# An attention and expert kernel: steps placed anew inside a software pipeline, and matmuls of zeros in TensorE's first gap

## The chip, the cores and the metric

The kernel runs on one core of a Trainium2 chip. The metric is device time in microseconds, 965.12 us as the median of three runs (964.37 to 965.25). The engines are named as in the profile: PE is TensorE's matmuls and PEld its weight loads, DVE is VectorE, ACT is ScalarE, POOL is GpSimd, and SP is SyncE, which here only issues DMAs.

## The reference, cut to what matters

The input x has 32 batches of 256 rows of 128 numbers. The block is attention with 16 heads of depth 8, followed by a mixture of 8 experts of which each row takes 2, and a shared expert.

```python
x = x + attn(layernorm(x))       # q, k, v, softmax(q k^T / sqrt(8)) v, then @ wo + bo
n = layernorm(x)
p = softmax(n @ router_w.T); w, e = top_k(p, 2); w = w / w.sum()
out = sum over the 2 experts of  w * (relu(n @ w_fc[e].T) ** 2) @ w_proj[e].T
x = x + out + (relu(n @ shared_fc.T) ** 2) @ shared_proj.T
```

Everything is float32. The kernel keeps that precision for the scores by splitting q and k into three bf16 parts each and taking six products of parts as 48 rows of one bf16 contraction.

## The kernel before, in words

The attention stage is a software pipeline over steps t = -3 to 33, one batch entering per step. Each step walks through the 16 heads h = 0 to 15, and every engine has its own list of what it does at each head; what an engine does within a step is in the order written, and semaphores tie the engines together. In step t:

- PE computes the scores of batch t, head by head (scores, L643), into three PSUM banks in turn, and the transposed scores of batch t-2 (scoresT, L666). Each waits for the bank to be free: scores for the row maximum of three heads ago (L1050), scoresT for the exp of two heads ago. Before the first head of a batch PE waits until that batch's q and k stacks are loaded (`stacked`).
- DVE takes the row maximum of each head of batch t (row_max, L1050), a reduction over a 128x512 bank, and splits the sixteen maxima into three bf16 parts in the next step (split_max).
- ACT takes the exp of the transposed scores of batch t-2 (L877), and PE multiplies them with v (pv, L677), four heads per group n, in two halves k. ACT copies the sums (o_copy, L884), PE turns them (oT, L689), DVE divides by the denominators, PE turns the result (concT, L705) and multiplies with wo (project_o, L712), and DVE adds x (residual, L1085) and takes statistics (stats_out, L1031, mean_variance, L1038).
- For the batches ahead, POOL normalises x (normalise_in), PE turns it (xnT, L617), ACT copies it, and PE computes q and k of batch t+2 (L624, L625) and v of batch t+1 (L632).
- q and k of batch t+2 are split in four links: ACT q_hi (L863), DVE qk_left (L1045), ACT qk_mid (L916), POOL qk_lo (L563). Then SP stores the parts to DRAM with six DMAs (L431, L434) and, in its next step, loads them back in stacked form with four (L413). These are what the first score of that batch waits for.
- For batch t-4 the router: POOL normalise_out, PE xn2T (L697) and route (L723). Every four steps there is a group of 30 small DVE operations (links) that choose experts and slots, and a count on PE. POOL scatters rows to their slots by four indirect DMAs per batch (scatter, L544), for batch t-10.

After step 33 the expert stage takes over: 55 chunks of 512 rows are multiplied with expert weights, and the results are gathered and summed. The change doesn't touch it.

In the order before, the PE work that is not scores or pv stands ahead of the scores of its head. qk_left stands at head 13 and qk_mid at head 14 of the step that computes q and k; second-layernorm means come behind head 15; POOL goes scatter, normalise_in, qk_lo, normalise_out. SP's step is: stack loads of batch t+1, the load of x, the maxima's DMAs of batch t-1, the stores of batch t+2.

Of the kernel before, what the change touches and what calls it, by code (L numbers as in the profile page):

```python
# [5 lines left out]
BF16 = mybir.dt.bfloat16  # L6
# [17 lines left out]
def wait(eng, sem, value):  # L24
    if value > 0:
        eng.wait_ge(sem, value)


def build(nc, x, wq, wk, wv, wo, bo, router_w, w_fc, w_proj, shared_fc, shared_proj, out):
# [15 lines left out]
    U = 4  # L45
# [57 lines left out]
    with ExitStack() as ctx:  # L103
# [394 lines left out]
        def _(pool):  # L498
# [49 lines left out]
            def normalise_in(b):  # L548
                if not 0 <= b < B:
                    return  # L550
                wait(pool, mv1_ready, b + 1)
                wait(pool, xn1_ready, b)
                wait(pool, xnT_done, b - 1)
                normalise(mv1, centred1, rstd1, xn1[:, b % 2, :, :], x_in[:, b % XR, :, :],
                          rstd1_steps, b).then_inc(xn1_ready, 1)
                pool.tensor_tensor(x_in[:, b % XR, :, :], x_in[:, b % XR, :, :],
                                   bo_sb[:, :].unsqueeze(1).broadcast_to([P, QB, D]), ALU.add).then_inc(xb_ready, 1)

            def qk_lo(b):
                if not 0 <= b < B:  # L560
                    return
                wait(pool, qk_mid_ready, b + 1)
                pool.tensor_tensor(qk_parts[:, b % 2, 2, :, :], qk_rest[:, :, :],  # L563
                                   qk_parts[:, b % 2, 1, :, :], ALU.subtract).then_inc(qk_lo_ready, 1)
# [41 lines left out]
        def _(pe):  # L606
            pe.wait_ge(consts_ready, 4)
            pe.wait_ge(consts_loaded, 16 * 6)
            pe.wait_ge(vpad_ready, 2)
            pe.wait_ge(route_ready, 10)  # L610

            def xnT_use(t):
                b = t + 2
# [113 lines left out]
            def count(g):  # L727
# [10 lines left out]
                                     skip_group_check=True)  # L738
                last.then_inc(counts_done, 1)

            def step(t):
                on = {d: 0 <= t + d < B for d in (2, 1, 0, -1, -2, -3, -4)}
                for h in range(H):
                    if h == 0 and on[2]:
                        xnT_use(t)
                    if h == 3 and on[1]:
                        project_v(t)
                    if h == 12 and on[2]:
                        project_qk(t)
                    if h == 5 and on[-1]:  # L750
                        maxT(t)
                    if h == 7 and on[-4]:
                        xn2T_use(t)
                    if h == 8 and on[-3]:
                        concT_use(t)
                    if h == 10 and on[-3]:
                        project_o(t)
                    if on[0]:
                        scores_free(t, h)
                    if on[-2]:  # L760
                        scoresT_free(t - 2, h)
                    for q in range(QB):
                        if on[0]:
                            scores(t, h, q)
                        if on[-2]:
                            scoresT(t - 2, h, q)
                    for k in range(QB):
                        if h == 1 + k and on[-3]:
                            pv(t - 3, G - 1, k)
                        if h - k in (5, 9, 13) and on[-2]:  # L770
                            pv(t - 2, (h - k) // 4 - 1, k)
                    if h == 10 and on[-4]:
                        route(t)
                    if h == 10 and t % U == 1 and 0 <= (t - 9) // U < GROUPS:
                        count((t - 9) // U)
                    if h == 4 and on[-3]:
                        oT(t - 3)

            def turn_rows(j):
                wait(pe, rows_loaded[j % V], 16 * (j // V + 1))  # L780
# [71 lines left out]
        def _(act):  # L852
# [94 lines left out]
            def step(t):  # L947
                on = {d: 0 <= t + d < B for d in (2, 1, 0, -1, -2, -3, -4)}
                if t == 1:
                    act.wait_ge(shared_loaded, 32)  # L950
                    act.activation(sfc_parts[:, 0, :], fc_sb[:, :], ACT.Copy).then_inc(sfc_hi_ready, 1)
                for h in range(H):
                    if h == 0 and on[2]:
                        xnT_copy(t)
                    if h == 3 and on[1]:
                        v_copy(t)
                    if h == 3 and on[-3]:
                        o_copy(t - 3, OG - 1)
                    if h == 5 and on[-1]:
                        mT_copy(t)  # L960
                    if h == 11 and t % U == 1 and 0 <= (t - 9) // U < GROUPS:
                        counts_copy((t - 9) // U)
                    if h == 11 and on[-4]:
                        logits_copy(t)
                    if h == 11 and on[-2]:
                        o_copy(t - 2, 0)
                    if h == 7 and on[-4]:
                        xn2T_copy(t)
                    if h == 8 and on[-3]:
                        concT_copy(t)  # L970
                    if h == 12 and on[2]:
                        q_hi(t)
# [39 lines left out]
        def _(dve):  # L1012
# [236 lines left out]
                                  ALU.mult).then_inc(y_kept, 1)  # L1249

            def step(t):
                on = {d: 0 <= t + d < B for d in (3, 2, 0, -1, -3)}
                if t == 1:
                    route_constants()
                    dve.wait_ge(sfc_hi_ready, 1)
                    dve.tensor_tensor(sfc_parts[:, 1, :], fc_sb[:, :], sfc_parts[:, 0, :],
                                      ALU.subtract).then_inc(sfc_ready, 1)
                for h in range(H):
                    for g, n in links_at(t, h):
                        link(g, n)  # L1260
                    if h < 4 and on[-1]:
                        split_max(t, h)
                    if h == 5 and on[-3]:
                        reciprocals(t - 3)
                    if h == 6 and on[-3]:
                        normalise(t - 3)
                    if h == 13 and on[2]:
                        qk_left(t)
                    if h == 10 and on[3]:
                        stats_in(t + 3)  # L1270
                    if h == 11 and on[3]:
                        mean_variance(stats1, stats1_done, mv1, mv1_ready, xn1_ready, t + 3)
                    if h == 11 and on[-3]:
                        residual(t - 3)
                    if h == 12 and on[-3]:
                        stats_out(t - 3)
                    if on[0]:
                        row_max(t, h)
                if on[-3]:
                    mean_variance(stats2, stats2_done, mv2, mv2_ready, xn2_ready, t - 3)  # L1280

            for t in range(FIRST, DRAIN):
                step(t)
# [89 lines left out]
```

## Time and profile before

| | |
|---|---|
| median of three runs | 965.12 us |
| the profiled execution | 964.48 us |
| its span | 962.8 us |
| mean granted clock of PE | 0.946 |
| PE busy | 882.2 us (92%) |
| PE weight loads | 571.1 us |
| DVE busy | 740.9 us (77%) |
| ACT busy | 579.8 us (60%) |
| POOL busy | 510.1 us (53%) |

Busy time is the time in which an engine executes; a wait on a semaphore is not in it. The granted clock is that of TensorE as a share of 2.4 GHz: 1.00 is 2.4 GHz and 0.50 is 1.2 GHz. Attention steps run from the start to about 545 us, the experts from there to the end.

### The profile page before, as it was taken

How to read it: one execution, taken by the hardware profiler on the slowest of the kernel's cores; microseconds unless marked ns; L12 is line 12 of the kernel's file. 1: busy time of each engine (PE TensorE's matmuls, PEld its weight loads, DVE VectorE, ACT ScalarE, POOL GpSimd, SP SyncE). 2: the span in 40 equal slices, each digit the busy share in tenths (PEclk: the TensorE clock that was granted, in tenths of full speed). 3: DMA queues.
4: the chain of work that ended last, by engine and by line, in shares of the span. 5: the costliest groups of instructions: out<-in, count | busy, mean ns of one | idle time of the engine just before them, and what ended most of it. 6: DMA issues, size and time to landing. Idle time of an engine off the chain costs nothing.

```text
span 962.8 us, 22324 instructions
## 1 busy us (share of the span) xinstructions
PE 882.2 (92%) x7696; PEld 571.1 (59%) x7696; DVE 740.9 (77%) x1786; ACT 579.8 (60%) x1164; POOL 510.1 (53%) x657
## 2 busy tenths in 40 slices
PE   2789999999898999999989988999999999999995
PEld 1334444444443444444434347799999999999985
DVE  2779989899998898989998437777777777777673
ACT  2157877687776777867777643345555454545541
POOL 5132433466665665656653426505555555555497
PEclk9569999899999999999999769899999999999998
DMA  5646354545454545453542002525555554554286
GB/s 124 140 91 146 98 121 106 125 117 137 120 133 118 136 121 133 116 138 101 147 109 63 26 12 75 172 66 166 156 156 169 146 173 147 166 150 143 65 276 218
DMA packets 108692, 123.28 MB, mean 128 GB/s; under 512 B 13798, under 2 KB 81510, under 8 KB 108582
## 3 DMA queue, kind: packets, MB, share of 16 engines
q1 hardware_dynamic: 99494, 102.70, 40.6%
q0 software_dynamic: 9088, 19.15, 6.4%
q8 instruction: 64, 1.05, 0.5%
q14 instruction: 46, 0.38, 0.1%
HBM read 69.91 MB, written 51.00 MB: 126 GB/s over the span
## 4 chain that ended last, share of the span: by engine, by line
PE 70%; DVE 12%; issue 5%; POOL 5%; ACT 4%; DMA 2%; SPq 1%; POOLq 0%; DVEq 0%
PE ps_o L677 13%; PE ps_s L643 11%; PE ps_s L801 10%; DVE neg_max L1050 6%; PE ps_st L817 6%; PE ps_o L817 5%; PE ps_turn L817 5%; PE ps_st L801 3%; PE ps_turn L689 2%; PE ps_shared L632 2%; POOL row_place L598 2%; PE ps_shared L712 2%; DVE qk_place L1045 2%; PE ps_shared L783 2%; PE ps_o L723 2%
## 5 line engine op out<-in xcount | busy, mean ns | idle before, releaser
L1050 DVE TENSOR_REDUCE neg_max<-ps_s 128x2 f32<-128x512 f32 x512 | 342.1, 684 | 62.6 <-PE ps_s L643 57.3
L877 ACT ACTIVATE prob_place<-ps_st 128x512 f32<-128x512 f32 x512 | 293.4, 600 | 68.7 <-PE ps_st L666 64.8
L643 PE MATMUL ps_s<-k_place,place 48*128 48x256 bf16 x1024 | 192.0, 286 | 36.7 <-DVE neg_max L1050 20.4
L589 POOL DMA_INDIRECT pair_rows<-x_place,mark_row x156 | 149.7, 960 | 140.9 <-DVE mark_row L1237 76.9
L666 PE MATMUL ps_st<-place,k_place 51*128 51x256 bf16 x1024 | 190.6, 283 | 2.4 <-ACT prob_place L877 2.4
L677 PE MATMUL ps_o<-prob_place,v_aug 128*32 128x256 f32 x2048 | 174.0, 414 | 0.7 <-ACT prob_place L877 0.7
L945 ACT ACTIVATE k_place<-prob_place 128x512 f32<-128x512 f32 x148 | 93.2, 631 | 124.4 <-DVE prob_place L1220 116.1
L643 PEld LDWEIGHTS ps_s<-k_place,place 48*128 48x128 bf16 x1024 | 63.9, 96 | 154.0 <-DVE neg_max L1050 96.0
L544 POOL DMA_INDIRECT slot_rows<-row_place,choice_row x128 | 126.0, 984 | 38.6 <-issue 31.8
L1220 DVE TENSOR_SCALAR prob_place<-ps_s 128x512 f32<-128x512 f32 x165 | 113.5, 691 | 10.2 <-PE ps_s L801 5.4
L527 POOL TENSOR_TENSOR rstd<-mv,eps_sb 128x2 f32<-128x2 f32 x64 | 12.7, 198 | 199.3 <-DVE mv L1038 196.1
L801 PE MATMUL ps_s<-xT_parts,fc_parts 128*128 128x512 f32 x351 | 90.2, 401 | 0.0
L945 ACT ACTIVATE prob_place<-prob_place 128x512 f32<-128x512 f32 x72 | 45.4, 631 | 58.5 <-DVE prob_place L1220 54.1
L677 PEld LDWEIGHTS ps_o<-prob_place,v_aug 128*32 128x32 f32 x2048 | 41.5, 111 | 59.1 <-issue 37.0
L666 PEld LDWEIGHTS ps_st<-place,k_place 51*128 51x128 bf16 x1024 | 62.0, 95 | 14.1 <-ACT prob_place L877 9.9
L801 PEld LDWEIGHTS ps_s<-xT_parts,fc_parts 128*128 128x128 f32 x351 | 63.1, 189 | 11.6
L563 POOL TENSOR_TENSOR qk_place<-qk_place 128x512 bf16<-128x512 f32 x32 | 37.0, 1156 | 56.6 <-ACT qk_place L916 56.6
L1210 DVE TENSOR_TENSOR fc_parts<-place,fc_parts 128x512 fp32r<-128x512 f32 x39 | 27.0, 692 | 44.5 <-ACT fc_parts L936 44.5
L817 PE MATMUL ps_o<-place,prob_place 128*128 128x128 f32 x416 | 48.6, 275 | 0.0
L817 PE MATMUL ps_turn<-place,k_place 128*128 128x128 f32 x416 | 48.6, 275 | 0.0
L817 PE MATMUL ps_st<-place,k_place 128*128 128x128 f32 x416 | 48.6, 275 | 0.0
L817 PEld LDWEIGHTS ps_turn<-place,k_place 128*128 128x128 f32 x416 | 47.5, 192 | 0.1
(163 smaller groups left out, 1451.1 us busy)
## 6 DMA issues: line engine op xcount, KB each, us to landing
k_parts<-qk_place SPq DMA_DIRECT2D x96, 128.0 KB
place<-q_parts SPq DMA_DIRECT2D x64, 192.0 KB, 3.8
k_place<-k_parts SPq DMA_DIRECT2D x64, 192.0 KB, 4.3
place<-slot_rows SPq DMA_DIRECT2D x39, 272.0 KB, 3.3
place<-in_w_fc SPq DMA_DIRECT2D x39, 256.0 KB, 3.1
place<-in_w_proj SPq DMA_DIRECT2D x39, 256.0 KB, 2.7
row_place<-pair_rows SPq DMA_DIRECT2D x32, 256.0 KB, 3.4
q_parts<-qk_place SPq DMA_DIRECT2D x32, 192.0 KB
```

Of the source, the lines that this page charges most:

```text
L544: pool.indirect_dma_start(out=slot_rows, out_offset=bass.IndirectOffsetOnAxis(choice_row[:, b // U % 2, r, at:at + 1], 0), in_=rows[:, b % ...
L563: pool.tensor_tensor(qk_parts[:, b % 2, 2, :, :], qk_rest[:, :, :], qk_parts[:, b % 2, 1, :, :], ALU.subtract).then_inc(qk_lo_ready, 1)
L589: pool.indirect_dma_start(out=pair_rows, out_offset=bass.IndirectOffsetOnAxis(mark_row[:, j % V, q:q + 1], 0), in_=y[:, j % V, q, :], in_o ...
L643: done = pe.matmul(ps_s[S_BANK[h]][:, q, :], q_stack[part, b % U, h // 2, q * P:(q + 1) * P], k_stack[part, b % U, h // 2, :], start=True, ...
L666: done = pe.matmul(ps_st[h % 2][:, k, :], k_stack[part, b % U, g // 2, k * P:(k + 1) * P], q_stack[part, b % U, g // 2, :], start=True, st ...
L677: last = pe.matmul(ps_o[32 * j:32 * j + 32, 0:S], v_aug[:, b % U, k, 4 * g + j, second:second + 2, :].rearrange("p a c -> p (a c)"), probs ...
L801: last = pe.matmul(ps_h[f][:, :], weights, xT_parts[:, b % V, a, :], start=n == 0, stop=n == len(PRODUCTS) - 1)
L817: last = pe.matmul(ps_y[b % V][:, q, :], hid[b % V][:, f, q * P:(q + 1) * P], proj_sb[:, f, :] if j is None else proj[:, j % V, f, :], sta ...
L877: act.activation(probs[:, other(h) % 8, :, :], ps_st[h % 2][:, :, :], ACT.Exp, scale=SCALE).then_inc(exp_done, 1)
L945: act.activation(hid[b % V][:, f, :], relu[:, f % 2, :], ACT.Square).then_inc(hid_done, 1)
L1050: dve.tensor_reduce(neg_max[:, b % 2, :, h], ps_s[S_BANK[h]][:, :, :], AX.X, ALU.max, negate=True).then_inc(max_done, 1)
L1220: dve.tensor_scalar(relu[:, f % 2, :], ps_h[f][:, :], 0.0, None, ALU.max).then_inc(relu_done, 1)
```

## The change

The PE, ACT and DVE work that stands between heads is given new heads and, on PE and ACT, stands behind the scores and exps of its head instead of ahead of them. A table AT holds the heads, and PV_AT those of the pv halves. q and k, one step before, are two steps now (heads 12 and 14), and q waits until qk_left of the batch before is done. qk_left goes to head 0 and qk_mid to head 1 of the following step. POOL's order becomes normalise_in, normalise_out, qk_lo, scatter. Matmuls of zeros are added on PE: 28 ahead of step 0's first score, and one ahead of each head in steps 0 and 1. Each is an identity times a 128x512 tile of zeros in bf16, written to a bank of the transposed scores that nothing reads before it is written again.

```diff
+FILL_FIRST = 28
+    AT = {"xnT": 0, "v": 3, "oT": 4, "mT": 5, "xn2T": 7, "concT": 9, "route": 10, "count": 10, "wo": 12, "q": 12, "k": 14}
+    PV_AT = [(5, 7), (9, 10), (13, 15), (1, 2)]
 # POOL
             for t in range(FIRST, DRAIN):
+                normalise_in(t + 3)
+                normalise_out(t - 3)
+                qk_lo(t + 2)
                 scatter(t - 10)
-                normalise_in(t + 3)
-                qk_lo(t + 2)
-                normalise_out(t - 3)
 # PE
+            pe.wait_ge(no_rows_ready, 1)
+            zeros = no_rows[:, :, :].rearrange("p q d -> p (q d)").bitcast(BF16)[:, 0:512]
-            def project_qk(t):
+            def project_q(t):
                 b = t + 2
                 wait(pe, shared_free, shared_after(t, "xnT"))
                 wait(pe, conc_ready, b - 4)
+                wait(pe, qk_rest_ready, b)
                 pe.matmul(ps_qk[:, 0, :], wq_sb[:, :], xnT[:, b % 2, :], start=True, stop=True)
+            def project_k(t):
+                b = t + 2
                 pe.matmul(ps_qk[:, 1, :], wk_sb[:, :], xnT[:, b % 2, :], start=True, stop=True,
                           skip_group_check=True).then_inc(qk_done, 1)
+            def fill(n, count):
+                for _ in range(count):
+                    pe.matmul(st_bank[n][:, :], ident_bf[:, :], zeros, start=True, stop=True, skip_group_check=True)
+                if t == 0:
+                    fill(0, FILL_FIRST)
                 for h in range(H):
-                    if h == 0 and on[2]:
-                        xnT_use(t)
-                    if h == 3 and on[1]:
-                        project_v(t)
...
+                    if on[0] and not on[-2]:
+                        fill(h % 2, 1)
                     if on[0]:
                         scores_free(t, h)
...
+                        if h == PV_AT[G - 1][k] and on[-3]:
                             pv(t - 3, G - 1, k)
+                        for n in range(G - 1):
+                            if h == PV_AT[n][k] and on[-2]:
+                                pv(t - 2, n, k)
+                    if h == AT["xnT"] and on[2]:
+                        xnT_use(t)
...
+                    if h == AT["wo"] and on[-3]:
+                        project_o(t)
+                    if h == AT["q"] and on[2]:
+                        project_q(t)
+                    if h == AT["k"] and on[2]:
+                        project_k(t)
 # ACT
                     if on[-2]:
                         exp(t - 2, h)
-                    if h == 14 and on[2]:
-                        qk_mid(t)
+                    if h == AT["xnT"] and on[2]:
+                        xnT_copy(t)
+                    if h == 1 and on[1]:
+                        qk_mid(t - 1)
+                    if h == AT["v"] and on[1]:
+                        v_copy(t)
+                    if h == PV_AT[G - 1][1] and on[-3]:
+                        o_copy(t - 3, OG - 1)
...
 # DVE
                 for h in range(H):
+                    if on[0]:
+                        row_max(t, h)
                     for g, n in links_at(t, h):
                         link(g, n)
-                    if h < 4 and on[-1]:
-                        split_max(t, h)
+                    if h == 0 and on[1]:
+                        qk_left(t - 1)
+                    if 1 <= h < 5 and on[-1]:
+                        split_max(t, h - 1)
...
-                    if h == 13 and on[2]:
-                        qk_left(t)
-                    if h == 10 and on[3]:
+                    if h == 9 and on[3]:
                         stats_in(t + 3)
-                    if h == 11 and on[3]:
+                    if h == 10 and on[3]:
                         mean_variance(stats1, stats1_done, mv1, mv1_ready, xn1_ready, t + 3)
-                    if h == 11 and on[-3]:
+                    if h == 12 and on[-3]:
                         residual(t - 3)
-                    if h == 12 and on[-3]:
+                    if h == 13 and on[-3]:
                         stats_out(t - 3)
-                    if on[0]:
-                        row_max(t, h)
-                if on[-3]:
-                    mean_variance(stats2, stats2_done, mv2, mv2_ready, xn2_ready, t - 3)
+                    if h == 14 and on[-3]:
+                        mean_variance(stats2, stats2_done, mv2, mv2_ready, xn2_ready, t - 3)
```

## Rows read from the trace of the kernel before

**Rows 1.** The page's part 1: busy us, share of the span, instructions.
```profile
PE 882.2 (92%) x7696; PEld 571.1 (59%) x7696; DVE 740.9 (77%) x1786; ACT 579.8 (60%) x1164; POOL 510.1 (53%) x657
```
**Rows 2.** Timeline of DVE, qk_left of steps 2 and 29: start us, us, instruction.
```profile
68.22 0.68 DVE L1045 TENSOR_TENSOR qk_place<-ps_turn,qk_place 128x512 f32<-128x512 f32 x1
...
498.81 0.68 DVE L1045 TENSOR_TENSOR qk_place<-ps_turn,qk_place 128x512 f32<-128x512 f32 x1
```
**Rows 3.** Windows of single steps: window, us, busy us, PEclk, DMA share, GB/s.
```profile
84.58:99.81 15.23, 14.53 (x157) 6.74 (x156) 13.60 (x33) 12.04 (x27) 5.86 (x11) 1.00 0.47 115
...
274.68:290.40 15.72, 14.54 (x158) 6.75 (x158) 15.02 (x44) 12.14 (x28) 10.31 (x15) 1.00 0.52 129
290.40:308.26 17.86, 16.42 (x174) 7.44 (x174) 15.64 (x50) 12.33 (x28) 9.86 (x15) 0.90 0.47 115
308.26:324.24 15.98, 14.53 (x157) 6.72 (x158) 14.00 (x36) 12.14 (x27) 9.36 (x15) 1.00 0.54 127
```
**Rows 4.** Chain of waits in a plain step: start us, us, what; PE's pieces left out.
```profile
97.78 0.68 DVE qk_place L1045
98.46 1.80 DVE neg_max L1050 x3
...
102.86 0.38 ACT v_aug L869
103.24 0.28 ACT o_sb L884
...
106.53 0.39 ACT xn2T_all L889
```
**Rows 5.** Timeline of the first steps, SP, PE and DVE.
```profile
21.68 0.42 SPq L413 DMA_DIRECT2D k_place<-k_parts  x1
...
27.22 1.03 PE L643 MATMUL ps_s<-k_place,place 48*128 48x256 bf16 x6 [8.71 <-DMA k_place<-k_parts]
27.86 1.89 DVE L1050 TENSOR_REDUCE neg_max<-ps_s 128x2 f32<-128x512 f32 x3 [8.64 <-PE ps_s L643]
...
37.50 0.68 DVE L1045 TENSOR_TENSOR qk_place<-ps_turn,qk_place 128x512 f32<-128x512 f32 x1
...
40.10 1.53 SPq L431 DMA_DIRECT2D q_parts<-qk_place  x3
...
41.44 0.68 DVE L1050 TENSOR_REDUCE neg_max<-ps_s 128x2 f32<-128x512 f32 x1
...
71.27 0.68 DVE L1050 TENSOR_REDUCE neg_max<-ps_s 128x2 f32<-128x512 f32 x1
```
**Rows 6.** Windows in the first gap, in step 1 and late in a step; columns as in rows 3.
```profile
21.60:27.20 5.60, 0.00 (x0) 0.00 (x0) 0.00 (x0) 0.00 (x0) 0.00 (x0) 0.50 1.04 187
45.00:50.00 5.00, 5.00 (x18) 1.83 (x17) 4.51 (x11) 0.10 (x1) 0.99 (x3) 0.50 0.89 169
288.00:291.00 3.00, 2.08 (x26) 0.73 (x22) 3.00 (x7) 2.49 (x7) 1.52 (x2) 1.00 0.00 0
```
**Rows 7.** Timeline of SP: stores (L431) and stack loads (L413) of two batches.
```profile
85.67 1.45 SPq L431 DMA_DIRECT2D q_parts<-qk_place  x3
...
90.16 0.33 SPq L413 DMA_DIRECT2D place<-q_parts  x1
...
91.46 0.42 SPq L413 DMA_DIRECT2D k_place<-k_parts  x1
...
244.06 1.44 SPq L431 DMA_DIRECT2D q_parts<-qk_place  x3
...
249.53 0.33 SPq L413 DMA_DIRECT2D place<-q_parts  x1
```
**Rows 8.** The stack loads of line 413: from issue to landing.
```profile
DMA to landing us min/median/max: 2.9/4.2/5.7
```
**Rows 9.** Chain of waits in the expert stage: nine 128x512 products.
```profile
701.09 2.09 PE ps_s L801 x9
```
**Rows 10.** Window behind the last steps, columns as in rows 3.
```profile
543.80:571.10 27.30, 25.32 (x163) 9.85 (x156) 5.15 (x23) 13.60 (x28) 9.92 (x12) 0.50 0.06 21
```

More of the change, by code:

```diff
@@ L739, in count @@
                 last.then_inc(counts_done, 1)
+            def fill(n, count):
+                for _ in range(count):
+                    pe.matmul(st_bank[n][:, :], ident_bf[:, :], zeros, start=True, stop=True, skip_group_check=True)
             def step(t):
                 on = {d: 0 <= t + d < B for d in (2, 1, 0, -1, -2, -3, -4)}
+                if t == 0:
+                    fill(0, FILL_FIRST)
                 for h in range(H):
-                    if h == 0 and on[2]:
-                        xnT_use(t)
-                    if h == 3 and on[1]:
-                        project_v(t)
[L748 to L757, printed above, removed]
+                    if on[0] and not on[-2]:
+                        fill(h % 2, 1)
                     if on[0]:
@@ L767, in step @@
                     for k in range(QB):
-                        if h == 1 + k and on[-3]:
+                        if h == PV_AT[G - 1][k] and on[-3]:
                             pv(t - 3, G - 1, k)
-                        if h - k in (5, 9, 13) and on[-2]:
-                            pv(t - 2, (h - k) // 4 - 1, k)
-                    if h == 10 and on[-4]:
+                        for n in range(G - 1):
[4 more added lines that the diff above has]
+                    if h == AT["v"] and on[1]:
+                        project_v(t)
+                    if h == AT["oT"] and on[-3]:
+                        oT(t - 3)
+                    if h == AT["mT"] and on[-1]:
+                        maxT(t)
+                    if h == AT["xn2T"] and on[-4]:
+                        xn2T_use(t)
+                    if h == AT["concT"] and on[-3]:
+                        concT_use(t)
+                    if h == AT["route"] and on[-4]:
                         route(t)
-                    if h == 10 and t % U == 1 and 0 <= (t - 9) // U < GROUPS:
+                    if h == AT["count"] and t % U == 1 and 0 <= (t - 9) // U < GROUPS:
                         count((t - 9) // U)
-                    if h == 4 and on[-3]:
-                        oT(t - 3)
+                    if h == AT["wo"] and on[-3]:
[4 more added lines that the diff above has]
+                        project_k(t)
             def turn_rows(j):
@@ L952, in step @@
                 for h in range(H):
[L953 to L972, printed above, removed]
                     if on[-2]:
                         exp(t - 2, h)
-                    if h == 14 and on[2]:
-                        qk_mid(t)
+                    if h == AT["xnT"] and on[2]:
+                        xnT_copy(t)
+                    if h == 1 and on[1]:
+                        qk_mid(t - 1)
+                    if h == AT["v"] and on[1]:
+                        v_copy(t)
+                    if h == PV_AT[G - 1][1] and on[-3]:
+                        o_copy(t - 3, OG - 1)
+                    if h == AT["mT"] and on[-1]:
+                        mT_copy(t)
+                    if h == AT["xn2T"] and on[-4]:
+                        xn2T_copy(t)
+                    if h == AT["concT"] and on[-3]:
+                        concT_copy(t)
+                    if h == AT["count"] and t % U == 1 and 0 <= (t - 9) // U < GROUPS:
+                        counts_copy((t - 9) // U)
+                    if h == AT["route"] and on[-4]:
+                        logits_copy(t)
+                    if h == max(PV_AT[1][1], AT["count"], AT["route"]) and on[-2]:
+                        o_copy(t - 2, 0)
+                    if h == AT["k"] and on[2]:
+                        q_hi(t)
                     if h == 4 and t % U == 0 and 0 <= t // U - 2 < GROUPS:
@@ L1251, in step @@
             def step(t):
-                on = {d: 0 <= t + d < B for d in (3, 2, 0, -1, -3)}
+                on = {d: 0 <= t + d < B for d in (3, 1, 0, -1, -3)}
                 if t == 1:
@@ L1266, in step @@
                         normalise(t - 3)
-                    if h == 13 and on[2]:
-                        qk_left(t)
+                    if h == 9 and on[3]:
+                        stats_in(t + 3)
                     if h == 10 and on[3]:
-                        stats_in(t + 3)
-                    if h == 11 and on[3]:
                         mean_variance(stats1, stats1_done, mv1, mv1_ready, xn1_ready, t + 3)
-                    if h == 11 and on[-3]:
+                    if h == 12 and on[-3]:
                         residual(t - 3)
-                    if h == 12 and on[-3]:
+                    if h == 13 and on[-3]:
                         stats_out(t - 3)
-                    if on[0]:
-                        row_max(t, h)
-                if on[-3]:
-                    mean_variance(stats2, stats2_done, mv2, mv2_ready, xn2_ready, t - 3)
+                    if h == 14 and on[-3]:
+                        mean_variance(stats2, stats2_done, mv2, mv2_ready, xn2_ready, t - 3)
             for t in range(FIRST, DRAIN):
```

## The prediction

> **What bounds the kernel now.** I read the page's busy shares first, then one step per stretch, then the chain of waits inside a step, and last SP's queue. PE is busy 92% of the span and DVE 77% [rows 1], and the change touches only the attention stage, so the question is what a step costs there. From the qk_left of step 2 to that of step 29 it is 498.81 - 68.22 = 430.59 us for 27 steps, 15.95 us each [rows 2]. The four windows [rows 3] show that steps differ: one without routing work takes 15.23 us, and of the next cycle of four three take 15.72, 17.86 and 15.98; with a plain one that is 64.8 us. In the plain step PE is busy 14.53 us and DVE 13.60, so PE has 0.7 us of slack. In the step of 15.72 DVE is busy 15.02: there DVE binds. In the step of 17.86 both are well used (16.42 and 15.64) and the granted clock is 0.90, which is a stay at 1.2 GHz of some 3.6 us inside it (0.10 of 17.86 over 0.5). Ahead of it PE is busy only 2.08 of 3.00 us, DVE 3.00 [rows 6].
>
> The chain of a plain step [rows 4] says where the 0.7 us go. Late in the step DVE holds the chain for 0.68 + 1.80 us, qk_left and then three row maxima in a row: heads 13 to 15 carry two pv groups, qk_left and the second statistics' end on top of their maxima. Near head 3 the chain leaves PE for ACT's v copy and o copy (0.38 + 0.28), and near head 8 for the xn2T copy (0.39). PE has queued scores to do beside these, so only a part of each is lost.
>
> The start is another regime. The first scores wait 8.71 us for k_place and start at 27.22; the first maximum of step 0 starts at 27.86, that of step 1 at 41.44, that of step 3 at 71.27 [rows 5]. From 21.6 us on the clock is 0.50, and between 45 and 50 us it still is, though PE is busy all of the 5.00 us [rows 6]: matmuls of 48 rows alone don't bring it back.
>
> **Part 1: the order inside a step.** Nothing is added or dropped; each step still issues the same matmuls, copies and DMAs. Three things go. The o copy moves from head 3 to head 2, before the v copy, so oT at head 4 no longer queues behind both; concT moves a head away from xn2T, so the wait on its copy is covered; qk_left leaves head 13 and the second mean moves from behind head 15 into head 14, so DVE's late pile of 2.5 us is spread. What PE cannot go below is its busy time: I take 14.6 us for a plain step, 0.6 less than now. In the step of 15.72 DVE's 15.02 stays, so about 15.1; in that of 17.86 DVE's 15.64 stays and the low-clock stay should mostly go, since the PE-poor stretch at heads 12 to 15 that comes just before it is what is levelled: 15.7. The fourth goes to 14.6. Floor of a cycle: 14.6 + 15.1 + 15.7 + 14.6 = 60.0 us.
>
> **Part 2: the wait that this makes.** qk_left of batch t+2 now runs at head 0 of step t+1, behind that step's first maximum, and its result must be split (ACT, head 1), finished (POOL), stored and reloaded (SP) before step t+2 may issue its first score. This closes a loop around one step, which the old order had with 4 us to spare: a load issued at 91.46 and landing 4.2 later is there at 95.7, and its step starts at 99.81 [rows 3, 7, 8]. Its length, by rows: 0.64 from score to first maximum (27.22 to 27.86) [rows 5]; 0.60 for the maximum, which is the pace of three in 1.80 [rows 4]; 2.60 from qk_left to the first store (37.50 to 40.10) [rows 5]; 4.49 from the first store to the first load where it is quick (85.67 to 90.16) and 5.47 where not (244.06 to 249.53); 1.30 to the last of four loads (90.16 to 91.46) [rows 7]; 4.2 to its landing, with ends of 2.9 and 5.7 [rows 8]. Sum 13.8 in the quick case, 14.8 with the slow store, 12.5 and 16.3 at the outer ends. DVE is rarely caught up in a full step, so I add 0.2 for lag, and 0.3 for now and then a slow issue: mean about 14.8, scattered by some 1 us. Every time it passes PE's 14.6 PE stands. For two equal limits with that scatter the mean of the larger is about half a microsecond above: 15.1 for the plain steps, 15.4 and 15.9 for the two with routing work, 15.1 for the fourth, 61.5 a cycle. Against 64.8 for a cycle with the clock stay and about 63.3 for one without it (such a stay costs up to half its length), 63.8 by the mean step, that is 2.3 us a cycle, and for seven cycles 16 to 17 us.
>
> SP's queue: the stores of batch t+2 now wait inside step t+1, and behind them stand the stack loads, the x load and the maxima's two DMAs for the batch before. The last go out about 10 us into the step and are wanted at its end, so this costs nothing unless the stores slip by 3 us. POOL: qk_lo moves behind normalise_out, whose input is now ready one head earlier, so it is done before qk_mid is (cost zero; without that cover up to 2 us of the loop). The scatters move behind qk_lo, where POOL is idle, but their DMAs then run beside the stores. In the trace the store-to-load time is 4.49 before scatters begin and 5.47 in a step that has them [rows 7]: that is 1 us at the worst, 0 at the best, as other steps with scatters are quick too. The Trainium skill (DMA: Bandwidth & Descriptors, Issuing engines are not separate DMA queues) says that DMAs started by any engine run on the same 16 DMA engines and interleave; by that rule the second figure would hold in each step, and it stands as a rival below.
>
> **Part 3: the zeros.** 28 matmuls of 128x512 ahead of step 0. The nearest row is the one-pass product of the same shape, nine in 2.09 us, 0.23 each at full clock [rows 9], and twice that, 0.46, at 1.2 GHz. 28 take 6.4 us at full clock, from about 17 to 24 us, all inside PE's gap; at half clock to the end 13 us, to 30 us, which would delay the first scores by 3 us. I take the first. The gap itself shrinks: the second batch's stores no longer run beside the first loads (qk_left of batch 1 waits for the first maximum), so the last load, issued at 21.68, should land in the usual 4.2, at 25.9 rather than 27.2. That leaves PE idle for 2 us, and the clock may or may not hold.
>
> Between heads of steps 0 and 1: 0.23 + 0.21 of scores is 0.44 at full clock, hidden beside the 0.60 of a maximum; at half clock 0.89, which is not. But here the loop binds anyway: 13.8 us a step, where DVE has only some 11 of work, so even 3 to 7 us at half clock cost nothing, and the fills can't buy more than the loop allows. First maxima then start at 26.5, 40.3 and 54.1, and step 2, at 0.50 for most of its length before and now at full clock, follows at 14.8: step 3 at 69.0 instead of 71.27 [rows 5]. The start gains 2.3 us, bounds -3 (28 cold fills) and +5.
>
> **The tail** (543.8 to 571.1 us at 0.50 [rows 10]) isn't touched in its order; whether PE's clock falls at the same place is chance. I count 0, with up to 8 us of gain.
>
> Sum: 962.8 - 2.3 - 16.5 = 944.0 of span, 945.7 with the 1.7 us that lie around it in the profiled execution (964.48), which is 0.6 under the median of the runs: 946.
>
> **Rivals.** (a) Only PE's floor counts: the loads land fast enough and the loop hides. A cycle is 60.0 us, 3.8 less by the mean, seven give 27, the start 2 and perhaps the tail some: about 934. For it: landings of 2.9 occur. Against: the median is 4.2. Chance 0.17. (b) The slow store is the rule, as the scatters now share its time, and the loop is 15.6 us: cycles of about 63.0, seven give 5, the start 2: 957. For it: the 5.47 row, and the skill's rule above. Against: quick steps with scatters. Chance 0.16. (c) The other side: the loop binds every step and feeds itself. Stores with scatters at 5.5 and loads at 5.7 make 16.3; each step has 1.7 us of standing PE at its head, which can also drop the clock. From a loop over 15.95 on the kernel is slower; at 16.3, 0.35 x 28 = 10 us, less 2 at the start: 973. For it: each of these ends is seen. Against: not together at the median. Chance 0.13. (d) The zeros don't hold the clock and the fills slow the first two steps: 16 heads x 0.89 + 4 = 18 us each, 8 more than the loop's, with the rest as forecast: 954. Chance 0.06, as 48-row matmuls at full occupancy did not lift the clock, but fills of 128 rows are half of this mix.
>
> **Chances.** The forecast, 940 to 952, has 0.48, with (a) to (d) as given. A measurement of this kernel can't tell 0.2%, 2 us either way, from no change: faster 0.82 from the forecast, (a), (d) and most of (b), same 0.04, slower 0.14. The range reaches from (a) to the near part of (c): 931 to 968.
>
> **What would show it.** Right: qk_left to qk_left near 15.1 to 15.4 with PE's wait at head 0 on the k_place DMA as a new line of some tenths a step; the three-maxima piece gone from the chain; fewer stays at 0.50 between 170 and 510 us; first scores near 26 us; the clock at full speed by 55 us. Wrong: waits on k_place over 1 us a step, a step mean over 15.9, store-to-load times over 5.5 throughout, or the first scores after 28 us.

## The result: slower, and the profile after

The changed kernel takes 990.38 us as the median of four runs (987.87 to 996.93) against 964.75, a ratio of 1.0285 with a 95% interval of 1.0254 to 1.0316: 26 us slower, where 19 us faster was forecast. Here and below a ratio is over fast runs alone; a run counts as slow when it is more than 1.5% above the fastest of its kernel. The profiled execution took 987.87 us with a span of 986.1. The page, its busy shares and the granted clock:

```profile
span 986.1 us, 22446 instructions
PE 908.8 (92%) x7753; PEld 573.2 (58%) x7756; DVE 743.8 (75%) x1786; ACT 587.4 (60%) x1164; POOL 510.6 (52%) x657
PEclk9559899799889978999998999999999999999998
```

DVE does the same work as in [rows 1]; PE's 27 us more are the zeros (some 24 us) and matmuls at 1.2 GHz. To see where 23.4 us of span went I split both executions at two points that exist in both, the first row maximum of step 3 and that of step 31. The timeline of DVE after has them (start us, us, instruction), with step 3's qk_left behind it:

```profile
84.33 0.69 DVE L1072 TENSOR_REDUCE neg_max<-ps_s 128x2 f32<-128x512 f32 x1 [0.84 <-PE ps_s L654]
84.93 0.68 DVE L1067 TENSOR_TENSOR qk_place<-ps_turn,qk_place 128x512 f32<-128x512 f32 x1
...
554.72 0.69 DVE L1072 TENSOR_REDUCE neg_max<-ps_s 128x2 f32<-128x512 f32 x1 [1.65 <-PE ps_s L654]
```

In the kernel before they are at 71.27 [rows 5] and 518.42:

```profile
518.42 0.68 DVE L1050 TENSOR_REDUCE neg_max<-ps_s 128x2 f32<-128x512 f32 x1
```

So:

| stretch | before | after | difference |
|---|---|---|---|
| start to step 3 | 71.3 | 84.3 | +13.1 |
| 28 steps, 3 to 30 | 447.2 (15.97 each) | 470.4 (16.80 each) | +23.2 |
| step 31 to the end | 444.3 | 431.4 | -12.9 |

Three separate effects. The waits of PE name a new one at once (engine, tile, line waited for: us in total, times, longest):

```profile
PEld ps_s L654 <- DMA k_place<-k_parts: 47.1, 20, 4.1
PE ps_s L654 <- DMA place<-mT: 34.3, 19, 3.0
```

In the kernel before neither stood among PE's waits from 100 to 500 us. place<-mT is the DMA of the row maxima. The chain of waits around the head of a step after (start us, us, what):

```profile
91.42 1.95 DMA k_parts<-qk_place
93.38 0.33 SPq L418
93.75 0.42 SPq L418
94.22 0.42 SPq L418
94.68 0.42 SPq L418
...
95.54 0.36 SPq L388
...
95.96 0.76 SPq L427
96.77 3.76 DMA place<-mT
...
100.78 0.37 PE ps_s L654
```

The stores land, SP issues the four stack loads, then x, then the two DMAs of the maxima, and the first score waits for the second of these. PE's list of a head holds the score of batch t and the transposed score of batch t-2, so at head 0 it waits for both the stacks of one and the maxima of the other. From the issue of the last load (94.68) to the first score are 6.10 us; I had 4.2.

At the start, PE's timeline shows the zeros (L754) and what came of them:

```profile
16.32 6.92 PE L754 MATMUL ps_st<-no_rows,ident_bf 128*128 128x512 bf16 x29
26.84 0.39 PE L654 MATMUL ps_s<-k_place,place 48*128 48x256 bf16 x2 [3.60 <-DMA k_place<-k_parts]
...
28.40 0.61 PE L754 MATMUL ps_st<-no_rows,ident_bf 128*128 128x512 bf16 x1
28.95 0.60 PE L654 MATMUL ps_s<-k_place,place 48*128 48x256 bf16 x2
```

They are over at 23.24 and PE stands for 3.60 us. The clock was at 2.4 GHz from 17.3 us on; it fell to 1.2 GHz at 27.6 and stayed there for 51 us. The windows of the after kernel (us, busy us of PE, PEld, DVE, ACT, POOL, PEclk, DMA share, GB/s) show PE with hardly a gap in these 51 us and with none in most of step 0, and still at half clock, and 0.92 over the steps. The last line is the same view of before, with 0.98:

```profile
27.60:78.70 51.10, 49.73 (x188) 15.74 (x191) 34.22 (x71) 11.96 (x24) 8.88 (x13) 0.50 0.36 90
29.00:43.00 14.00, 14.00 (x41) 4.01 (x41) 8.36 (x16) 0.60 (x2) 3.86 (x6) 0.50 0.51 123
...
85.00:540.00 455.00, 416.63 (x4309) 185.17 (x4308) 388.86 (x1042) 336.23 (x713) 231.28 (x340) 0.92 0.49 115
...
72.00:504.00 432.00, 401.20 (x4302) 185.58 (x4300) 390.27 (x1043) 327.40 (x711) 234.67 (x344) 0.98 0.50 123
```

### The profile page after: what moved, and what is told of

It reads as the page before. It is cut to its first block, busy times and chain, and to the rows that moved or that the text cites. A ratio compares the mean times of both kernels' runs of the same rounds, so it can differ in the third digit from the quotient of the medians.

```text
span 986.1 us, 22446 instructions
## 1 busy us (share of the span) xinstructions
PE 908.8 (92%) x7753; PEld 573.2 (58%) x7756; DVE 743.8 (75%) x1786; ACT 587.4 (60%) x1164; POOL 510.6 (52%) x657
## 4 chain that ended last, share of the span: by engine, by line
PE 58%; DVE 13%; DMA 10%; SPq 6%; issue 6%; POOL 5%; ACT 1%; POOLq 0%; DVEq 0%; ACTq 0%
PE ps_s L823 11%; PE ps_s L654 7%; PE ps_o L688 7%; DMA place<-mT 6%; PE ps_st L839 6%; PE ps_o L839 6%; DVE neg_max L1072 6%; PE ps_turn L839 5%; PE ps_st L823 4%; DMA k_parts<-qk_place 2%; SPq L418 2%; PE ps_st L677 2%; PE ps_shared L805 2%; SPq L436 2%; PE ps_st L754 1%
## 5 line engine op out<-in xcount | busy, mean ns | idle before, releaser
L654 PE MATMUL ps_s<-k_place,place 48*128 48x256 bf16 x1024 | 201.3, 295 | 44.5 <-DMA place<-mT 34.3
```

The source lines that it names most:

```text
L654: done = pe.matmul(ps_s[S_BANK[h]][:, q, :], q_stack[part, b % U, h // 2, q * P:(q + 1) * P], k_stack[part, b % U, h // 2, :], start=True, ...
```

## The experiments

**The loop, undone.** The split of q and k goes back into the step that computes them, and k with it from head 14 to head 12; every other new place and the zeros stay.

```diff
-    AT = {..., "q": 12, "k": 14}
+    AT = {..., "q": 12, "k": 12}
 # POOL
-                normalise_out(t - 3)
                 qk_lo(t + 2)
+                normalise_out(t - 3)
 # ACT
-                    if h == 1 and on[1]: qk_mid(t - 1)
+                    if h == 14 and on[2]: qk_mid(t)
 # DVE
-                    if h == 0 and on[1]: qk_left(t - 1)
+                    if h == 13 and on[2]: qk_left(t)
```

> The changed kernel with the split of q and k back in the step that computes them: k at head 12, qk_left at head 13, qk_mid at head 14, qk_lo ahead of normalise_out. The new places of everything else and the fills stay. Theory L: the loop is gone, the step is set by PE and DVE again, 15.2 to 15.6 us or below 15.97 of before in any case; start of steps 0 and 1 still slow by the fills; 950 to 965. Rival C: step 16.5 or more, 980 or more.

Measured: 938.68 us (ratio 0.9761, 0.9703 to 0.9818), steps 3 to 30 at 15.45. It went below what I expected. The order on PE isn't the culprit: without the loop it is a gain.

**The loop, alone.** The kernel before with only the split chain moved.

```diff
 # PE, project_qk
                 wait(pe, conc_ready, b - 4)
+                wait(pe, qk_rest_ready, b)
 # POOL
-                qk_lo(t + 2)
                 normalise_out(t - 3)
+                qk_lo(t + 2)
 # ACT
-                    if h == 14 and on[2]: qk_mid(t)
+                    if h == 1 and on[1]: qk_mid(t - 1)
 # DVE
-                    if h == 13 and on[2]: qk_left(t)
+                    if h == 1 and on[1]: qk_left(t - 1)
```

> The kernel before with one thing moved: qk_left and qk_mid go from heads 13 and 14 to head 1 of the next step (and on POOL qk_lo behind normalise_out, so that neither waits for the other). Theory L (the loop alone is what lengthens the steps): the mean step from 3 to 30 rises from 15.97 to 16.8 or more, 25 to 40 us slower than before, with the maxima's DMA or the k_place DMA ahead of each step's first score. Rival (the loss comes from how the other steps were placed together with it): 15.6 to 16.1, within 5 us of before.

Measured: 982.41 us (1.0178, 1.0135 to 1.0220), steps at 16.92. PE's waits have the same two lines as in the changed kernel:

```profile
PEld ps_s L644 <- DMA k_place<-k_parts: 48.9, 22, 8.6
...
PE ps_s L644 <- DMA place<-mT: 30.8, 16, 2.9
```

The step is what was expected. The total is 18 us above before where 25 to 40 were expected. In the profiled execution, the slowest of four (980.9 to 987.3), 27 us more in the steps and 4 at the start stand against an end that is 8 us shorter. One moved chain gives a step as long as that of the changed kernel.

**The maxima's DMAs ahead of the loads.** SP's step in the changed kernel, reordered.

```diff
+                b = t - 1
+                if 0 <= b < B:
+                    wait(sp, shared_free, shared_after(t, "mT"))
+                    ...            # the two DMAs of the maxima
                 b = t + 1
                 if 0 <= b < B:     # the four stack loads
                     ...
-                b = t - 1          # and no longer here
```

> The changed kernel with one edit on SP: the two DMAs of the maxima go out ahead of the four stack loads. Theory L (the loop over one step ends in the maxima's DMAs, which queue behind the loads): the time from the last load's issue to the first scores falls from 6.0 to about 4.2 us and the mean step from 16.8 to 15.2 to 15.6, which is 34 to 45 us less in 28 steps minus what PE's own work takes, so 945 to 960. Rival C (steps are longer because TensorE's clock is low more often, by the order on PE): the step stays at 16.5 or more, 980 to 990.

Measured: 976.14 us (1.0135, 1.0102 to 1.0169), steps at 16.18. Theory L gets the direction, and 0.6 us a step where 1.2 to 1.6 were expected. The wait on the maxima is gone, but that on the last load stays at 5.08 us, not 4.2; the waits and the chain of this kernel:

```profile
PEld ps_s L654 <- DMA k_place<-k_parts: 44.2, 27, 3.2
PE ps_s L654 <- DMA k_place<-k_parts: 31.3, 24, 2.7
```
```profile
95.45 5.08 DMA k_place<-k_parts
...
100.57 0.28 PE ps_s L654
```

The median of 4.2 us [rows 8] is over all four loads of a burst; the first score waits for the last, which lands later: in the kernel before the four take 3.3, 4.0, 4.6 and 5.1 us on the mean.

**No zeros.** Both kinds taken out of the changed kernel (the two calls of fill).

> The changed kernel without both kinds of zero matmuls, its step order kept. Theory F (the fills between heads cost the start, since the clock fell and a head then takes 1.08 us instead of 0.6): steps 0 and 1 fall from 21.3 and 19.8 us to about 14 to 15.5 each, set by the loop, so 10 to 13 us less, about 977. Rival (the start was lost to the loop, not to the fills): within 3 us of 988 to 990. The mean step from 3 to 30 should stay at 16.8 in both.

Measured: 985.85 us (1.0225, 1.0204 to 1.0246). Steps 0 and 1 are 14.8 and 15.3 us instead of 21.3 and 19.8, step 3 is reached at 73.6, 10.8 us earlier. The zeros are most of what the start cost. The total fell by only 4.5, below the 10 to 13 expected. In the profiled execution, the slowest of five, the steps went up to 17.10, with the clock low for 89 us of them against 68; the last experiment comes back to this.

**The zeros in the order before.** Both kinds in the kernel before, nothing moved.

> The kernel before with both kinds of zero matmuls and no step moved. Theory F: if the clock falls in the gap behind the 28 zeros, each head of steps 0 and 1 takes about 1.08 us on PE, so 5 to 7 us more per step and some 10 us slower than before, about 975. If the clock holds there, steps 0 to 2 are shorter by about 5 to 8 us, 957 to 960. The steps from 3 on as before, 15.97.

Measured: nine runs scatter between 945.5 and 977.5, with a median of 961.64 against 962.68 of the kernel before. The ratio of 0.9898 (0.9850 to 0.9947) is over four of them, 945.5 to 957.4. The gain is 1% at best; in the profiled execution (952.9) the same zeros do help at the start, and PE's timeline says why:

```profile
18.07 7.59 PE L745 MATMUL ps_st<-no_rows,ident_bf 128*128 128x512 bf16 x28
25.50 0.38 PE L619 MATMUL ps_shared<-ident,qk_place 128*128 128x128 f32 x2
...
26.99 0.39 PE L645 MATMUL ps_s<-k_place,place 48*128 48x256 bf16 x2 [0.90 <-DMA k_place<-k_parts]
```

They start 1.8 us later and take 0.27 us each, so part of them ran at half clock; xnT of batch 2 comes behind them, and PE stands for 0.90 us instead of 3.60. The clock stays at 1.00 from there to 66 us, steps 0 to 2 take 13.6, 11.8 and 13.0 us instead of 13.6, 12.7 and 17.1, and step 3 is reached at 65.9 instead of 71.3.

**A longer first fill, three ways.** FILL_FIRST = 42 in the changed kernel; in the one with the split chain at home; and in the kernel before, there without the zeros between heads.

> The changed kernel with 42 instead of 28 matmuls of zeros in the gap, so that they end at about 26.5 us, where the first scores can start, instead of 23.2. Theory G (the clock fell because PE stood 3.6 us behind the 28): the clock stays at 1.00 past 27 us, heads of step 0 take 0.65 us, and steps 0 and 1 are as long as the loop, 15 to 15.5 us instead of 21.3 and 19.8: 10 to 11 us less, about 978. Rival Z (zeros between heads don't hold the clock whatever the gap): it falls within step 0 all the same, steps of 18 to 21 us, 985 or more.

Measured: 993.88 us (1.0279, 1.0224 to 1.0335). Theory G is right on the place and wrong on the sum. With no gap the clock held through step 0, which took 16.4 us. Then PE stood at the head of step 1, waiting for the loop, and the clock fell there for 27 us, so step 1 took 20.6:

```profile
28.00:43.00 15.00, 11.58 (x56) 4.35 (x56) 12.55 (x29) 2.51 (x5) 3.88 (x6) 1.00 0.49 114
43.70:71.00 27.30, 26.38 (x102) 9.09 (x105) 18.64 (x36) 7.04 (x15) 5.03 (x7) 0.50 0.35 79
```
```profile
43.77 0.60 PE L654 MATMUL ps_s<-k_place,place 48*128 48x256 bf16 x2 [3.93 <-DMA k_place<-k_parts]
```

> The changed kernel with the split of q and k back in its own step (as in the run a_qk_home) and 42 zero matmuls in the gap. There the 28 ended 0.8 us ahead of the first scores, so theory G expects nothing from the 14 more but a start later by about 2 to 3 us and no fall of the clock before 45 us: 938 to 944. Rival: a longer fill moves the clock's state for the better, 930 to 936.

Measured: 936.93 us (0.9703, 0.9661 to 0.9744), step 3 at 73.7. The total lies between the two ranges expected. The expectation of no fall before 45 us missed by one: it came at 44.0, behind a stand of 1.16 us on a row maximum, and step 1 took 17.4 us.

> The kernel before with 42 zero matmuls in the gap and none between heads. If the zeros between heads are what keeps the clock up in steps 0 and 1 (b_fills: 13.6, 11.8 and 13.0 us at full clock), it falls within step 0 or 1 here and step 2 is as long as in before, 16 to 17 us: 962 to 968. If the gap alone was the cause, steps of 13.6, 11.8 and 13.0 as in b_fills, 955 to 960.

Measured: 964.87 us (1.0012, 0.9985 to 1.0038). There was no gap ahead of the first score here. The clock was up at first and fell at 34.2, with PE at work 3.55 of 5 us just before, all but v on 48 rows, and step 2 took 17.9. So the zeros between heads are what holds the clock in steps 0 and 1 of this order, given that it is up.

```profile
29.00:34.00 5.00, 3.55 (x21) 1.40 (x20) 5.00 (x9) 0.38 (x1) 0.00 (x0) 1.00 0.81 152
34.20:68.00 33.80, 29.30 (x150) 11.68 (x150) 27.08 (x66) 12.35 (x24) 9.23 (x16) 0.50 0.49 108
```

**Numbers for the zeros.** The moving operand of every added matmul is read from wq; the results are written to the same unread bank.

```diff
-            zeros = no_rows[:, :, :].rearrange("p q d -> p (q d)").bitcast(BF16)[:, 0:512]
+            zeros = wq_sb[:, :].bitcast(BF16).rearrange("p (n a) -> p n a", a=2)[:, :, 1].unsqueeze(1).broadcast_to([P, 4, P])
```

> The changed kernel with numbers in place of the zeros: each of the added matmuls takes the upper halves of wq (128 bf16 columns, read four times) instead of 512 columns of zeros. In the changed kernel the clock stayed at 0.50 for 51 us through steps 0 to 2 though PE had no gap, half of its time on zeros. Theory D (products of zeros don't lift the clock, those of numbers do): the clock rises within step 0, steps 0 and 1 take 15 to 17 us, 8 to 10 less in all, about 980. Rival (what is multiplied makes no difference): steps 0 and 1 at 21 and 20 us again, 987 to 995.

Measured: 993.56 us (1.0297, 1.0254 to 1.0340). Theory D falls: steps 0 and 1 took 21.7 and 19.8 us, and the clock stayed low for 55 us, in an execution of 1004.0 us, the slowest of the four. Numbers don't lift the clock here any more than zeros do. Whether numbers between heads would hold it once it is up was not tried.

**No zeros, no loop.** The first experiment's order with neither kind of zeros.

> The changed kernel with the split of q and k back in its own step and no zero matmuls at all. What the zeros are worth there: before's cold start took to 71.27 for step 3, a_qk_home's took to 71.61, with the clock low for 10 us in step 1; so 938 to 945 if the gain of a_qk_home is all in the steps from 3 on, and above 945 if the zeros carry part of it.

Measured: 929.09 us (0.9658, 0.9601 to 0.9715), 61 us below the changed kernel and 36 below the one before: the best of all versions. Step 3 is reached at 69.3, the steps take 15.12. The zeros carried no part of the gain here: the same kernel with 28 and with 42 of them in the gap is 10 and 8 us slower. Only 2 and 4 us of that lie ahead of step 3 in the profiled executions. The rest lies in the steps behind it, which hold no zeros, but where the clock was low for 24 and 17 us with them and never without; why is open. Its windows, a plain step and the stretch in which the clock never fell:

```profile
98.30:113.00 14.70, 14.17 (x156) 6.62 (x156) 13.20 (x33) 12.39 (x27) 5.84 (x11) 1.00 0.51 119
62.50:536.00 473.50, 445.53 (x4948) 207.52 (x4944) 428.04 (x1164) 389.69 (x822) 264.06 (x384) 1.00 0.49 119
```

**Is the low clock the cause in the steps?** Over three kernels with the loop, more time at 0.50 in steps 3 to 30 went with longer steps (37 us and 16.18, 68 and 16.80, 106 and 17.35). To part the two, 8 more zeros go ahead of each step's first score in the changed kernel, where PE stands anyway.

```diff
             def scores_free(b, h):
+                if h == 0 and b >= 2:
+                    wait(pe, max_done, H * b + 1 - S_AGO[0])
+                    for _ in range(8):
+                        pe.matmul(s_bank[0][:, :], ident_bf[:, :], zeros, start=True, stop=True, skip_group_check=True)
                 if h == 0:
                     wait(pe, stacked[b % 2], STACKED * (b // 2 + 1))
```

> The changed kernel with 8 more matmuls of zeros at the head of every step from 2 on, written to the bank of head 0 while PE stands there for the loads, 1.8 us each time at full clock. Over the profiles of the kernels with the loop so far, each us at 0.50 between steps 3 and 31 goes with 0.4 us more: 68 us low and 16.80 us a step in the changed kernel, 106 low and 17.35 with numbers for zeros, 37 low and 16.18 with the maxima first. Theory S (standing at the step's head lets the clock fall, and that is the larger part of the loss): less than 35 us low, the mean step at 15.8 to 16.2, 968 to 978. Rival (the low clock is a symptom and the loop alone sets the step): the step stays at 16.6 or more, as the zeros only fill a wait, 987 to 995.

Measured: 991.11 us (1.0298, 1.0189 to 1.0408). The steps had 1.00 on the mean:

```profile
88.00:525.00 437.00, 421.46 (x4345) 189.26 (x4344) 373.99 (x995) 318.68 (x687) 224.81 (x332) 1.00 0.49 116
```

and still took 16.83 us each, so the kernel got no faster, as the rival has it. That does not clear the low clock, as the added zeros have a price of their own. The traces tell more when each step's first score is set against the landings that it waits for, those of the last load and of the maxima.

- In the changed kernel it starts within 0.5 us of the later landing in 24 of the 28 steps. There the loop sets the step. In the other four (9, 13, 19 and 21), with 6 to 14 us at half clock each, PE was still at work on the step before, and the first score came 1.3 to 4.2 us behind the landings: 10 us in all beyond the usual lag of 0.25.
- With 8 zeros at the head, PE had the full clock, but in ten steps the zeros themselves ended too late, by up to 1.7 us and once by 2.7: again 10 us in all.
- Without the zeros, and with numbers for them, such lateness is 20 us, which is the larger part of what makes these steps longer (17.10 and 17.35) than the changed kernel's 16.80.

Step 19 of the changed kernel, as a window, with its last load, the maxima's DMAs and the first score of step 20 (on the mean the load lands 5.2 us after its issue and the second of the maxima's 3.9, so both were there by 367.4):

```profile
351.52:371.54 20.02, 20.02 (x158) 8.08 (x158) 13.44 (x32) 12.56 (x26) 8.25 (x12) 0.66 0.42 101
...
361.71 0.42 SPq L418 DMA_DIRECT2D k_place<-k_parts  x1
...
362.64 1.48 SPq L427 DMA_DIRECT2D place<-mT  x2
...
371.54 0.28 PE L654 MATMUL ps_s<-k_place,place 48*128 48x256 bf16 x1
```

And the end of step 17 with the 8 zeros, whose last maxima were there by 337.4:

```profile
333.06 1.48 SPq L427 DMA_DIRECT2D place<-mT  x2
...
336.76 1.90 PE L651 MATMUL ps_s<-no_rows,ident_bf 128*128 128x512 bf16 x8
338.59 0.28 PE L658 MATMUL ps_s<-k_place,place 48*128 48x256 bf16 x1
```

So theory S is right in part. Of the 23 us that the steps lost, an estimate from these lags puts 10 down to PE at half clock and 13 to the loop itself: without the four late steps' excess a step of the changed kernel is 16.4 us. No run removes the low clock without adding work, so this split is read from the traces and not measured by a run.

## Why the prediction was wrong

The forecast of the span was 42 us short: 40 of these are steps 3 to 30 (16.80 us each, where 61.5 for a cycle of four, 15.4 each, were forecast), 15 are the start, and 13 come back at the end. In the steps, the step of the prediction that failed is the last term of the loop in part 2. Means over steps 3 to 29, each worked out from the starts of the instructions in question (first score to qk_left, to the first store, to the first load, to the last load, to the next step's first score):

| term | forecast | after | maxima first | with 8 zeros |
|---|---|---|---|---|
| score to qk_left | 1.24, and 0.2 of lag | 1.24 | 1.28 | 1.10 |
| qk_left to store | 2.60 | 2.67 | 2.61 | 2.61 |
| store to first load | 4.49 to 5.47 | 5.11 | 5.44 | 5.39 |
| to the last load | 1.30 | 1.49 | 1.54 | 1.52 |
| to the first score | 4.2 | 6.32 | 5.20 | 6.23 |
| sum | 14.8 | 16.83 | 16.08 | 16.84 |

The points follow one another from one first score to the next, so the terms add up to the step whether the loop binds or not; the kernel before gives 15.93 that way, with 8.4 us for the last term. That the loop binds is shown by the last term itself: in 24 of 28 steps the first score starts within 0.5 us of the later landing, and PE's own 14.5 [rows 3] doesn't show.

The last term was 2.1 us short. 1.0 of that is the landing: 4.2 is the median of four loads, while the last of them is what counts (5.2). [rows 5] held the warning: 21.68 to 27.22 is 5.5 us, and the prediction put its excess down to the stores beside it. After, with no stores beside it, the same load took 21.71 to 26.84, 5.1. Another 0.7 are the maxima's two DMAs, which stand behind the loads and x on SP's queue, which the same head waits for, and which were costed at nothing ("unless the stores slip by 3 us"). The prediction has them go out about 10 us into the step. By its own terms the last load goes out at 9.6 to 10.6 us; the second of the maxima's follows 2.1 us behind that (94.68 to 96.77) and takes 4 us to land, so it is there after 15.7 us at the earliest, later than the 15.1 of a plain step. The last 0.4 are PE's lateness at half clock, which the prediction named in rival (c) and gave no price.

**The floor of the new order** (part 1) was right to within 1 us: 14.6, 15.1, 15.7 and 14.6 us forecast for a cycle of four, 60.0; without loop and zeros a cycle takes 14.7, 15.4, 16.6 and 14.3, 61.0 us. The miss is in the step that took 17.86 before, 16.6 for 15.7. PE is busy 14.17 of 14.70 us in a plain step, and there is no stay at 0.50 in the steps. The 0.85 us a step between 15.97 and 15.12 is the gain that the loop took away and turned into a loss of 0.83.

**The scatters beside the stores** (rival b): store to load is 5.11 after and 5.03 before by the same means, so the new place of the scatters costs 0.1 us on the mean. The rule of the Trainium skill in DMA: Bandwidth & Descriptors (Issuing engines are not separate DMA queues), that DMAs of all issuing engines run on the same 16 DMA engines and interleave, doesn't part the two orders: both had 5 us on the mean, between the 4.49 and the 5.47 of the prediction. That rival falls as the cause of the loss.

**Rival (c)** came nearest, with 0.13 of the chances. Its loop of 16.3 us is the 16.4 measured without the late steps, though by way of the last term alone and not of slow stores as well. Its low clock, named as a consequence, came too (0.92 against 0.98), and by the estimate above it took another 0.4 us a step. Its 973 us was still 17 short: it had 10 us of loss in the steps, where 23 came, and a gain at the start, where 13 were lost.

**The zeros** (part 3, and rival d): 6.9 us for 29 of them (the 28 and that of head 0) and first scores at 26.8 were near the forecast (6.4 and 25.9). "The clock may or may not hold" was said and then costed at nothing, on the ground that the loop binds steps 0 and 1. That is the second step of the prediction that failed. The loop didn't bind there: a head took 1.08 us rather than 0.89, for two scores on the same 48 rows take 0.54 us at half clock, and 16 of these with q, k, v and xnT make 21.3 us. Of the 13.1 us that the start lost, the run without zeros gives back 10.8; the remaining 2.3 are the loop at 14.8 to 15.9 a step. So (d), with 0.06, came true beside (c). The reading of [rows 6] behind it was too narrow: between 45 and 50 us PE was not on 48 rows alone, but for 2.0 us on q and k, which use 128 rows, and the clock stayed at 0.50 all the same. From before's chain of waits:

```profile
47.86 1.15 PE ps_turn L624 x2
49.01 0.85 PE ps_turn L625 x2
```

**The tail** gained 12.9 us. Before, the clock is low from 543.8 to 571.1 [rows 10]; in none of the profiled kernels with the new order does that stay come back, and each reaches its end 7 to 14 us sooner from step 31 on. That it comes from the new places on PE is likely; it was not tried by itself, and the kernel before with the loop alone also gained 8.

## What to carry to other kernels

Before a step of a software pipeline is moved across the step's border, write down the whole loop that it closes, up to every semaphore that the first instruction of the next round waits for, with the issue of each DMA in its queue and the landing of the last one; if that sum isn't well under the step, leave the step where it is. Read a landing from the row where someone waited for it, not from a median over a burst. That the terms of a loop add up to the step proves nothing; look at whether the first instruction starts right behind the landing. Filler work for the clock pays only if it joins on to the real work: with a gap left behind it, its own time is then paid at half speed. Even joined on it need not pay: the fastest kernel here has none.

## What the runs showed of the hardware

- Two matmuls of 256 columns on the same 48 rows take 0.54 us at 1.2 GHz, and a 128x512 bf16 matmul 0.54. PE, at work in 49.73 of 51.10 us, for the most part on an even mix of these, stayed at 1.2 GHz throughout; with numbers for zeros it was 55 us. The kernel before came back to 2.4 GHz at 66.0 us, in step 2, where transposed scores and pv on 128 rows stand beside the scores; what of these did it was not tried.
- In the kernel before with zeros the same mix held the full clock through steps 0 and 1 when it was up to begin with, and step 2, without zeros, held it to 66 us and beyond. Without zeros between heads, PE at work 3.55 of 5 us on scores of 48 rows and one v, it was lost.
- Stands of PE of 3.60, 3.93 and 1.16 us came just ahead of a fall, one of 0.90 did not bring one. A stand does not always bring a fall: between 23 and 540 us the changed kernel stood 16 times for 1 us or more at full clock; 11 of these came ahead of a fall, and five, of 1.2 to 1.9 us, did not.
- The last of four stack loads issued in a row landed 5.1 to 5.2 us after its issue, while the median over the four is 4.2.
